# Six projection banks, the gate in the output's bank, and a causal mask added by TensorE in a mixer

## Chip, cores and metric

One core of one Trainium2 chip runs the whole program. The metric is the device time of one execution in microseconds (us). TensorE (PE), VectorE (DVE), ScalarE (ACT), GpSimd (POOL) and SyncE (SP, which issues the DMAs) each run their own program and meet at semaphores.

## What is computed

The input is 8 sequences of 512 tokens with 128 features. First comes a mixer, then two layers of windowed attention and feed-forward. The change lies in the mixer:

```python
x = inp.reshape(B, T, H, ch)                       # 16 heads of 8 channels
logA = einsum(W_logA, x)[..., 0] + b_logA[:, 0]
XBC = silu(einsum(W_XBC, x) + b_XBC)               # X: 8, Bm: 64, Cm: 64 a head
cum = cumsum(swapaxes(logA, 1, 2), axis=-1)
diff = cum[..., :, None] - cum[..., None, :]
A_ss = where(causal, exp(where(causal, diff, 0.0)), 0.0)
G = einsum('bihn,bjhn->bhij', Cm, Bm)
Y = einsum('bhij,bjhc->bihc', A_ss * G, X)
gate = einsum('hoc,bthc->btho', W_gate, x) + b_gate
return (gate * Y).reshape(B, T, D) @ W_out.T + b_out
# caller: x = x + mixer(layernorm(x)); a second layernorm feeds the layers
```

## The kernel before

The mixer takes one sequence s after the other. A sequence is cut into NT = 4 chunks of 128 tokens. Inside a chunk the product with the decays is made in full (`products`, `differences`, `intra`); what earlier chunks bring comes over a state (transposes Bt of B, sums of states dS, transposes sT, `inter`). There is no planner: each engine's order is written out by hand in its `body(s, before, after)`, where `before` and `after` say that there is a sequence on that side, and parts of sequences s - 1, s and s + 1 are interleaved. `has(engine, counter, s, k)` waits until k events of a counter have come in sequence s.

TensorE's body begins with 16 projections of 32 rows each (`ROUNDS`: B0 B2 B4 B6 B1 B3 B5 B7, then the same of C; pair p stands in row group p // 2). Between them it puts intra of the last batch of s - 1 (after the fourth), X, three inter of s - 1 and the output projection of s - 1, and the gate comes last (L379 to L400). These results take turns in four of the eight PSUM banks, psP and psG (`held`, L141 to L151); psD holds the differences of two heads, psG also the products of two heads, psY the sum of intra, psI what inter, the norms' transposes, log_a and the output need. `ring_wait_free` waits for whoever reads the bank's former content (`read_by`).

Then come eight steps k, two heads each. `products(k)` (L418) puts B times C of two heads into psG, `differences(k + 1)` (L434) puts cum_i - cum_j of the next two into psD, out of rows of_i and of_j: bf16 rows that twelve DMAs of SP spread per sequence (L257 to L262) after VectorE has split cum in three parts (L711 to L720). ScalarE takes the exponential (decay, L531), VectorE multiplies it with the product (AG, L744), GpSimd sets what is not causal to zero (L586), and intra (L310) multiplies by X, four heads at a time. Between them stand chunk_sums (L402: the banks "start" and "fade"), the parts of the states (`states`, L326), the transposes for the norms (`turn_first` at k = 4, `turn_second` at k = 1), and log_a at k = 5. ScalarE evicts Bt at L551 and the projections with silu at L517 (it loads another function table where silu and exp change). VectorE computes both norms, the running sum (cumulate, L627), the gate (L737), `combine` and `add_output` (L634 to L660). GpSimd's select:

```python
ag = AG[:, h % (2 * HQ), :].rearrange("p (c i) -> p c i", i=P)
pool.affine_select(ag, ag, pattern=[[0, NT], [1, P]], compare_op=ALU.is_ge, fill=0.0, base=0,
                   channel_multiplier=-1).then_inc(causal_done[1], 1)
```

## Time and profile before

| | |
|---|---|
| runs | 1231.99, 1244.12, 1245.26 us; median 1244.12 |
| profiled execution | 1247.12 us |
| its span, mean granted TensorE clock | 1245.4 us, 0.913 |
| PE busy | 1076.3 us (86%) |
| DVE, ACT, POOL busy | 907.1 (73%), 758.9 (61%), 608.0 us (49%) |

The span goes from the first to the last instruction of one execution. Busy times are sums over an engine; matmuls are pipelined and the ends of their rows are modelled, so the time from one start to the next says more of a group's cost than its length. The granted clock is 1.0 at 2.4 GHz and 0.5 at 1.2 GHz; a value between is a mean over both. An arrow in brackets names the idle time before an instruction and what ended it.

### The profile page before, as it was taken

The numbers are of one execution on the slowest core, as the hardware profiler recorded it, in microseconds if no ns is written. First come the engines' busy times: TensorE is split into PE (matmuls) and PEld (weight loads), VectorE is DVE, ScalarE is ACT, GpSimd is POOL, SyncE is SP. The second block draws the span as 40 slices with busy tenths as digits, with TensorE's granted clock in tenths as the row PEclk, the third lists the DMA queues.
The fourth block names the chain that finished last, engine by engine and source line by source line (L and its number), as shares of the span: only waits on it lengthen the run. The fifth ranks groups of instructions, "written<-read, shape, count | busy, mean of one in ns | idle before, by whom it ended". The sixth has DMA issues, their size and how long they took to land.

```text
span 1245.4 us, 30703 instructions
## 1 busy us (share of the span) xinstructions
PE 1076.3 (86%) x10976; PEld 751.1 (60%) x10976; DVE 907.1 (73%) x1676; ACT 758.9 (61%) x1347; POOL 608.0 (49%) x440
## 2 busy tenths in 40 slices
PE   5989899898998567888988998998998998998875
PEld 2655646465565445666666666666666666666642
DVE  3645545655466479898898898898889889889821
ACT  4655445555457146777677677678668668668541
POOL 1312314223132257757666666666766766666600
PEclk9879767888689869999999999999999999999985
DMA  3200000000000021010010010011011011111000
GB/s 112 92 4 5 0 3 0 3 3 0 3 0 4 13 83 23 14 27 14 21 26 16 18 26 22 14 28 22 15 27 31 21 26 30 24 22 31 23 10 8
DMA packets 20941, 26.95 MB, mean 22 GB/s; under 512 B 3276, under 2 KB 13068, under 8 KB 20492
## 3 DMA queue, kind: packets, MB, share of 16 engines
q1 hardware_dynamic: 20876, 26.08, 8.3%
q8 instruction: 41, 0.67, 0.2%
q14 instruction: 24, 0.20, 0.0%
HBM read 8.28 MB, written 2.10 MB: 8 GB/s over the span
## 4 chain that ended last, share of the span: by engine, by line
PE 23%; DVE 16%; issue 14%; ACT 9%; POOL 2%; DVEq 1%; ACTq 0%; POOLq 0%
PE f_bank L996 8%; PE f_bank L1006 4%; DVE f_by_cos L1427 3%; DVE f_ssq L1436 2%; PE f_bank L1092 2%; PE f_bank L1138 2%; DVE f_top L1475 2%; ACT f_probs L1236 2%; ACT L1236 1%; ACT L1208 1%; PE f_bank L1116 1%; ACT f_V_here L1229 1%; DVE f_by_sin L1432 1%; DVE f_by_sin L1431 1%; DVE f_o_tok L1462 1%
## 5 line engine op out<-in xcount | busy, mean ns | idle before, releaser
L1303 POOL TENSOR_TENSOR f_qk_n<-f_by_cos,f_by_sin 128x512 f32<-128x512 f32 x128 | 162.9, 1273 | 231.6 <-DVE f_by_sin L1432 179.3
L1307 POOL TENSOR_TENSOR f_rnorm<-f_ssq_c,f_half_neg 128x16 f32<-128x16 f32 x64 | 186.6, 2916 | 7.0
L996 PE MATMUL f_bank<-f_wqkv_part,f_hT_part 128*128 128x512 f32 x576 | 152.2, 410 | 26.6 <-DVE f_hT_part L1349 23.8
L586 POOL TENSOR_SCALAR_AFFINE_SELECT m_AG<-m_AG 128x512 f32<-128x512 f32 x128 | 85.6, 688 | 153.7 <-DVE m_AG L744 153.7
L744 DVE TENSOR_TENSOR m_AG<-m_G,m_decay 128x512 f32<-128x512 f32 x128 | 82.2, 683 | 97.6 <-PE m_G L430 97.5
L1427 DVE TENSOR_TENSOR f_by_cos<-f_qk,f_cos_t 128x512 f32<-128x512 f32 x128 | 134.1, 1047 | 12.6 <-ACT f_qk L1221 11.5
L996 PEld LDWEIGHTS f_bank<-f_wqkv_part,f_hT_part 128*128 128x128 f32 x576 | 106.9, 193 | 58.2 <-issue 26.7
L1311 POOL TENSOR_TENSOR f_qk_n<-f_qk_n,f_rnorm 128x1024 f32<-128x1024 f32 x64 | 121.8, 1904 | 6.6
L1221 ACT ACTIVATE f_qk<-f_bank 128x512 f32<-128x512 f32 x128 | 76.0, 593 | 77.6 <-PE f_bank L996 75.9
L996 PE MATMUL f_bank<-f_h2n_part,f_w1s_part 128*128 128x512 f32 (+1 forms) x288 | 94.8, 439 | 22.1 <-ACT f_hid L1208 17.6
L1475 DVE TENSOR_REDUCE f_top<-f_bank 128x4 f32<-128x512 f32 x128 | 87.6, 684 | 27.6 <-PE f_bank L1138 27.1
L1477 DVE TENSOR_TENSOR f_less<-f_bank,f_top 128x512 f32<-128x512 f32 x128 | 88.5, 692 | 4.4
L531 ACT ACTIVATE m_decay<-m_diff 128x512 f32<-128x512 f32 x128 | 69.3, 595 | 36.5 <-PE m_diff L444 36.2
L569 POOL TENSOR_TENSOR m_rstd<-m_var_eps,m_half_neg 128x4 f32<-128x4 f32 x16 | 16.2, 1012 | 153.6 <-DVE m_var_eps L618 152.8
L386 PE MATMUL m_ring<-m_xnT,m_w_whole 32*128 32x512 f32 x144 | 83.3, 796 | 8.7 <-DVE m_state L693 6.5
L430 PE MATMUL m_G<-m_CT,m_BT 64*128 64x128 f32 x1024 | 86.3, 315 | 3.1 <-DVE m_AG L744 3.1
L1245 ACT ACTIVATE f_PT<-f_bank 128x512 f32<-128x512 f32 x128 | 70.5, 611 | 29.5 <-PE f_bank L1092 29.5
L1436 DVE TENSOR_REDUCE f_ssq<-f_sq 128x8 f32<-128x512 f32 x128 | 86.4, 675 | 0.0
L430 PEld LDWEIGHTS m_G<-m_CT,m_BT 64*128 64x128 f32 x1024 | 73.2, 216 | 18.7 <-issue 18.2
L1236 ACT ACTIVATE f_probs<-f_less 128x512 f32<-128x512 f32 x128 | 76.1, 632 | 8.3 <-DVE f_less L1477 7.8
L1092 PE MATMUL f_bank<-const,f_probs 128*128 128x128 f32 x512 | 73.2, 287 | 8.8 <-ACT f_probs L1236 8.8
L1223 ACT ACTIVATE f_sq<-f_bank 128x512 f32<-128x512 f32 x128 | 76.3, 596 | 0.0
(159 smaller groups left out, 2472.6 us busy)
## 6 DMA issues: line engine op xcount, KB each, us to landing
f_V_prev<-f_V_here SPq DMA_DIRECT2D x112, 130.0 KB, 2.3
f_w<-wf SPq DMA_DIRECT2D x2, 1557.0 KB, 6.8
X<-x SPq DMA_DIRECT2D x8, 256.0 KB, 2.7
out<-X SPq DMA_DIRECT2D x8, 256.0 KB, 2.3
m_w_whole<-wm SPq DMA_DIRECT2D x1, 1096.0 KB, 7.2
const<-consts SPq DMA_DIRECT2D x1, 816.0 KB, 4.4
m_of_i<-m_cum_parts SPq DMA_DIRECT2D x48, 8.0 KB
m_of_j<-m_cum_parts SPq DMA_DIRECT2D x48, 8.0 KB
```

The lines of the kernel that those rows point to most:

```text
L430: mm = pe.matmul(psG[e][:, cols], BT[r, p, cols], CT[r, p, cols], start=True, stop=True)
L586: pool.affine_select(ag, ag, pattern=[[0, NT], [1, P]], compare_op=ALU.is_ge, fill=0.0, base=0, channel_multiplier=-1).then_inc(causal_don ...
L996: mm = pe.matmul(out, stationary(a), moving(b), start=(i == 0), stop=(i == 2))
L1092: mm = pe.transpose(psS[e][:, p * P:(p + 1) * P], probs[:, e * 4 + p, :], ident)
L1236: act.activation(probs[:, h, :], less[:, h, :], ACT.Exp).then_inc(probs_done[0], 1)
L1303: pool.tensor_tensor(qk_n[:, part], by_cos[:, part], by_sin[:, part], ALU.add).then_inc(rot_done[0], 1)
L1307: pool.tensor_tensor(rnorm[:, :], ssq_c[:, :], half_neg[:, :], ALU.pow).then_inc(rnorm_done[0], 1)
L1311: pool.tensor_tensor(heads, heads, rnorm[:, :].unsqueeze(2).broadcast_to([P, 2 * HEADS, DH]), ALU.mult).then_inc(unit_done[0], 1)
L1427: dve.tensor_tensor(c, x, cos_t[:, G[0], u, i, :].unsqueeze(1).broadcast_to([P, HEADS, DH]), ALU.mult).then_inc(cos_done[0], 1)
L1436: dve.tensor_reduce(ssq[:, i * HEADS:(i + 1) * HEADS], sq[:, i, :].rearrange("p (h d) -> p h d", d=DH), AX.X, ALU.add).then_inc(ssq_done[0 ...
L1475: dve.tensor_reduce(top[:, h], scores, AX.X, ALU.max).then_inc(top_done[0], 1)
L1477: dve.tensor_tensor(less[:, h, :], scores, top[:, h].unsqueeze(2).broadcast_to([P, 4, P]), ALU.subtract).then_inc(less_done[0], 1)
```

## The change

It keeps what is computed. In words:

- Banks: projections, X, transposes and states take turns in six banks (psP, psD, psG); their order over the banks is written out. The gate leaves the ring and is put into psY, the bank of intra's sum, behind a wait for combine (mix_done), with a counter gate_full; intra of batch 0 waits for gate_done.
- Order on TensorE: B0 B2 B4 B6, intra of s - 1, B1 B3, X, B5 B7 C0 C2, three inter, C4 C6 C1 C3 C5 C7, output, gate. Then differences(0), products(0), Bt0, Bt1; the chunk sums at k = 1, Bt at k = 2 and 3, sums of states at k = 4, transposes of states at k = 6, turn_first at 5, log_a at 6, turn_second at 7, intra at k = 3, 5, 7.
- Mask: ahead of a pair's differences four matmuls of a bf16 identity quarter (64 x 64) with a bf16 mask (64 x 512, 0 or -1e30) write both banks of psD with start=True; the differences are added to them. GpSimd's selection and its counter go, and intra waits for VectorE's ag_done. GpSimd's sum x_plus stands at k = 3, the roots at k = 0 and 2.
- Order on VectorE: the third part of cum behind X's bias, the first norm of s + 1 ahead of combine, the second norm of s - 1 spread over the time from the gate to k = 4, the states at k = 5 and 6, the running sum at k = 7. On ScalarE: squares at k = 0, start and fade at k = 1, Bt at k = 0, 2, 3.

The core of the diff (turn_B, sums_of_states, turn_states, fade_x, run_states and take_states are the branches of the old `states` under names of their own; project takes the projections by name; residual is x_plus):

```diff
+        ident_b = sb("m_ident_b", [P, P], BF16)
+        causal_b = sb("m_causal_b", [P, NS + P], BF16)
...
-        ring_banks = psP + psG
-        projections = [k + str(p) for k, p in ROUNDS]
...
+        ring_banks = psP + psD + psG
+        later = [f"Bt{i}" for i in range(2)] + ["start", "fade"] + [f"Bt{i}" for i in range(2, 6)] + ["dS0", "dS1", "sT0", "sT1"]
+        held = [["B0", "X", "C5"] + later[0::2], ["B2", "B5", "C7"] + later[1::2], ["B4", "B7", "C6", "D0"],
+                ["B6", "C0", "C1", "D1"], ["B1", "C2", "C3", "G0"], ["B3", "C4", "G1"]]
+        place = {name: (b, u) for b in range(6) for u, name in enumerate(held[b])}
+        uses = [len(names) - (names[-1][0] in "DG") for names in held]
+        ring_full = [sem(f"m_ring_full{b}") for b in range(6)]
...
+        read_by |= {"G0": (ag_done, MH - 1), "G1": (ag_done, MH), "D0": (decay_done, MH - 1), "D1": (decay_done, MH)}
         read_by |= {f"Bt{i}": (bt_done, i + 1) for i in range(6)}
...
-                has(pe, xT2_done, s - 1, 0)
+                has(pe, x1_done, s - 2)
...
-            def turn_second(s):
+            def turn_second(s, after):
                 has(pe, x1_done, s)
+                if after:
+                    has(pe, la_done, s + 2)
...
-                has(pe, causal_done, s, HQ * b + HQ)
+                has(pe, ag_done, s, HQ * b + HQ)
                 if b == 0:
                     has(pe, xs_done, s)
-                    has(pe, mix_done, s, 0)
+                    has(pe, gate_done, s)
...
                         has(pe, la_done, s + 1)
-                    else:
-                        has(pe, xT2_done, s, 0)
+                    has(pe, xT2_done, s, 0)
...
+                project("B0 B2 B4 B6")
+                if before:
+                    intra(BATCHES - 1, s - 1)
+                project("B1 B3")
+                bank = ring_wait_free(pe, "X", s)
+                for t in range(NT):
+                    mm = pe.matmul(bank[:, t * P:(t + 1) * P], xnT[:, t * P:(t + 1) * P],
+                                   w_rest[:, W_X - W_SPLIT:W_X - W_SPLIT + D], start=True, stop=True)
+                filled(mm, "X")
+                project("B5 B7 C0 C2")
+                if before:
+                    for c in range(NT - 1):
+                        inter(c, s - 1, True)
+                project("C4 C6 C1 C3 C5 C7")
+                if before:
+                    project_out(s - 1)
+                has(pe, mix_done, s, 0)
+                pe.matmul(psY[:, :], w_whole[:, W_G:W_G + D], xnT[:, :], start=True, stop=True).then_inc(gate_full[1], 1)
...
                     if k == 0:
                         pe.wait_ge(ones_done, 64)
                         has(pe, rows_done, s)
-                    has(pe, decay_done, s, 2 * k)
+                        ring_wait_free(pe, "D0", s)
+                        ring_wait_free(pe, "D1", s)
+                        pe.nop(nofuse=True)
+                        pe.wait_ge(converted, 4)
+                    else:
+                        pe.wait_ge(converted, 4)
+                        has(pe, decay_done, s, 2 * k)
+                    for e in range(2):
+                        r = slice(NS * e, NS * e + NS)
+                        for half in range(2):
+                            pe.matmul(psD[e][NS * half:NS * half + NS, :], ident_b[r, r],
+                                      causal_b[r, NS - NS * half:NS - NS * half + P].unsqueeze(1)
+                                      .broadcast_to([NS, NT, P]), start=True, stop=False, skip_group_check=True)
                     for c in range(NT):
                         cols = slice(c * P, (c + 1) * P)
                         for e in range(2):
                             r, p = slice(NS * e, NS * e + 6), ORDER[2 * k + e] // 2
-                            mm = pe.matmul(psD[e][:, cols], of_j[r, p, cols], of_i[r, p, cols], start=True, stop=True)
+                            mm = pe.matmul(psD[e][:, cols], of_j[r, p, cols], of_i[r, p, cols], start=False, stop=True,
+                                           skip_group_check=True)
                             if c == NT - 1:
                                 mm.then_inc(diff_full[1], 1)
 
...
                 differences(0)
+                products(0)
+                turn_B(0, s)
+                turn_B(1, s)
                 for k in range(MH // 2):
...
-                    if k == 0:
-                        chunk_sums()
+                    if k:
+                        products(k)
                     if k + 1 < MH // 2:
                         differences(k + 1)
-                    if before and k == TURN_AT:
-                        turn_second(s - 1)
+                    if k == 1:
+                        chunk_sums()
+                    if k in (2, 3):
+                        turn_B(2 * k - 2, s)
+                        turn_B(2 * k - 1, s)
+                    if k == 4:
+                        sums_of_states(0, s)
+                        sums_of_states(1, s)
+                    if k == 6:
+                        turn_states(0, s)
+                        turn_states(1, s)
                     if after and k == TURN1_AT:
                         turn_first(s + 1)
                     if after and k == LOG_A_AT:
                         log_a_of(s + 1)
-                    states(2 * k, s)
-                    states(2 * k + 1, s)
-                    if k and k % 2 == 0:
-                        intra(k // 2 - 1, s)
+                    if before and k == TURN_AT:
+                        turn_second(s - 1, after)
+                    if k in (3, 5, 7):
+                        intra((k - 3) // 2, s)
...
+                act.activation(ident_b[:, :], cst[:, C_ID:C_ID + P], ACT.Copy).then_inc(converted, 1)
+                act.activation(causal_b[:, :], cst[:, C_CAUSAL:C_CAUSAL + NS + P], ACT.Copy).then_inc(converted, 1)
...
-                    if k == 0:
+                    if k == 1:
                         bank = ring_wait_full(act, "start", s)
...
-                    if before and k == TURN_AT:
-                        second_norm(s - 1)
-                    if after and k == 1:
+                    if k in (0, 2, 3):
+                        for n in ((0, 1), (), (2, 3), (4, 5))[k]:
+                            bank = ring_wait_full(act, f"Bt{n}", s)
+                            has(act, delta_done, s, 0)
+                            act.activation(B_tok[:, n // 2, (n % 2) * 512:(n % 2) * 512 + 512], bank[:, :],
+                                           ACT.Copy).then_inc(bt_done[1], 1)
...
+                    if after and k == 0:
                         squares(s + 1)
...
-                    for n in (2 * k - 2, 2 * k - 1):
-                        if 0 <= n < 6:
-                            bank = ring_wait_full(act, f"Bt{n}", s)
-                            has(act, delta_done, s, 0)
-                            act.activation(B_tok[:, n // 2, (n % 2) * 512:(n % 2) * 512 + 512], bank[:, :],
-                                           ACT.Copy).then_inc(bt_done[1], 1)
+                    if before and k == TURN_AT:
+                        second_norm(s - 1)
...
-                    for h in (2 * k, 2 * k + 1):
-                        has(pool, ag_done, s, h + 1)
-                        pool.nop(nofuse=True)
-                        ag = AG[:, h % (2 * HQ), :].rearrange("p (c i) -> p c i", i=P)
-                        pool.affine_select(ag, ag, pattern=[[0, NT], [1, P]], compare_op=ALU.is_ge, fill=0.0, base=0,
-                                           channel_multiplier=-1).then_inc(causal_done[1], 1)
-                    if after and k == 2:
+                    if after and k == 0:
                         inverse_root(0, s + 1)
+                    if before and k == 2:
+                        inverse_root(1, s - 1)
+                    if k == 3:
+                        residual()
...
-                has(dve, part_done, s, 2)
-                dve.tensor_tensor(rest2[:, :], rest1[:, :], part2[:, :], ALU.subtract).then_inc(rest_done[1], 1)
-                has(dve, rest_done, s, 2)
-                dve.tensor_copy(cum_parts[64:64 + MH, :], rest2[:, :]).then_inc(part_done[1], 1)
...
-                if before:
-                    combine(s - 1, 0)
-                    combine(s - 1, 1)
-                if before:
-                    add_output(s - 1)
+                has(dve, part_done, s, 2)
+                dve.tensor_tensor(rest2[:, :], rest1[:, :], part2[:, :], ALU.subtract).then_inc(rest_done[1], 1)
+                has(dve, rest_done, s, 2)
+                dve.tensor_copy(cum_parts[64:64 + MH, :], rest2[:, :]).then_inc(part_done[1], 1)
                 if after:
                     dve.wait_ge(s_x, (s + 2) * 16)
                     norm(0, s + 1, 0)
                     norm(0, s + 1, 1)
-                bank = ring_wait_full(dve, "gate", s)
+                if before:
+                    combine(s - 1, 0)
+                    combine(s - 1, 1)
+                    add_output(s - 1)
+                has(dve, gate_full, s)
                 has(dve, mix_done, s, 0)
-                dve.tensor_scalar(gate[:, :], bank[:, :], w_rest[:, W_BG - W_SPLIT:W_BG - W_SPLIT + 1], None,
...
+                if before:
+                    has(dve, x1_done, s - 1)
+                    norm(1, s - 1, 0)
...
                     if before and k == 0:
+                        second_squares(s - 1)
+                    if after and k == 1:
+                        norm(0, s + 1, 2)
+                    if k == 2:
+                        fade_x(s)
+                    if before and k == 2:
+                        norm(1, s - 1, 2)
+                    if after and k == 3:
+                        norm(0, s + 1, 3)
+                    if before and k == 4:
                         norm(1, s - 1, 3)
-                    states(2 * k, s)
-                    states(2 * k + 1, s)
-                    if after:
-                        if 2 <= k < 4:
-                            norm(0, s + 1, k)
-                        if k == LOG_A_AT + 1:
-                            cumulate(s + 1)
+                    if k == 5:
+                        run_states(s)
+                    if k == 6:
+                        take_states(s)
+                    if after and k == 7:
+                        cumulate(s + 1)
```

## Rows read from the trace of the kernel before

**Rows 1.** Two stretches; busy us (instructions) per engine, mean granted clock, DMA.

```profile
0.00:436.00 436.00, 373.02 (x3912) 234.07 (x3912) 230.90 (x400) 221.56 (x379) 119.48 (x168) 0.83 0.06 17
436.00:1245.40 809.40, 703.30 (x7064) 517.00 (x7064) 676.16 (x1276) 537.36 (x968) 488.52 (x272) 0.96 0.10 24
```

**Rows 2.** Stretches, one per sequence: PE, PEld, DVE, ACT, POOL, clock, DMA, GB/s.

```profile
57.10:110.10 53.00, 47.12 (x491) 30.26 (x489) 28.70 (x51) 27.62 (x47) 14.51 (x19) 0.81 0.01 4
...
161.54:218.41 56.87, 53.73 (x492) 32.75 (x490) 28.97 (x51) 27.45 (x47) 14.53 (x19) 0.70 0.01 2
...
218.41:268.66 50.25, 44.23 (x491) 28.73 (x489) 28.83 (x51) 27.61 (x47) 14.51 (x19) 0.86 0.01 2
...
375.34:433.34 58.00, 42.46 (x577) 27.86 (x575) 33.78 (x59) 26.39 (x45) 15.07 (x21) 0.93 0.01 3
```

**Rows 3.** Timeline of TensorE, sequence 4, stretch A; start us, us, line, count, [idle before].

```profile
218.41 1.12 PE L386 MATMUL m_ring<-m_xnT,m_w_whole 32*128 32x512 f32 x2
...
220.49 0.69 PE L386 MATMUL m_ring<-m_xnT,m_w_whole 32*128 32x512 f32 x1 [0.96 <-DVE m_state L693]
...
221.63 1.08 PE L320 MATMUL m_Y<-m_AG,m_x_spread 128*32 128x128 f32 x32
...
226.44 1.12 PE L386 MATMUL m_ring<-m_xnT,m_w_whole 32*128 32x512 f32 x2
...
227.49 0.67 PE L369 MATMUL m_I<-m_CT,m_state 128*32 128x128 f32 x16
...
232.30 1.16 PE L302 MATMUL m_I<-m_w_rest,m_y_gated 128*128 128x128 f32 x8
...
234.45 1.13 PE L400 MATMUL m_ring<-m_xnT,m_w_whole 128*128 128x512 f32 x2
...
235.50 0.40 PE L444 MATMUL m_diff<-m_of_i,m_of_j 6*128 6x128 bf16 x8
```

**Rows 4.** Timeline of the other engines in the same stretch.

```profile
218.62 1.28 ACT L517 ACT_TABLE_LOAD   x1 [1.48 <-PE m_G L430]
...
218.85 1.25 DVE L744 TENSOR_TENSOR m_AG<-m_G,m_decay 128x512 f32<-128x512 f32 x2
...
221.16 0.63 SPq L261 DMA_DIRECT2D m_of_i<-m_cum_parts  x1
...
228.78 0.64 SPq L262 DMA_DIRECT2D m_of_j<-m_cum_parts  x1
...
229.90 0.69 ACT L517 ACTIVATE m_CT<-m_ring,m_w_rest 128x512 f32<-128x512 f32 x1 [2.17 <-PE m_I L369]
...
230.48 1.26 ACT L517 ACTIVATE m_CT<-m_G,m_w_rest 128x512 f32<-128x512 f32 x2
```

**Rows 5.** Timeline of TensorE and ScalarE, first part of stretch B.

```profile
235.83 1.16 PE L430 MATMUL m_G<-m_CT,m_BT 64*128 64x128 f32 x16
...
240.21 0.18 PE L413 MATMUL m_ring<-m_heads_b,m_cum_parts 80*128 80x16 bf16 x1 [2.89 <-DVE m_gate L737]
...
247.70 1.07 ACT L551 ACTIVATE m_B_tok<-m_ring 128x512 f32<-128x512 f32 x2
...
248.34 1.97 PE L334 MATMUL m_ring<-const,m_BT 128*128 128x128 f32 x8 [1.80 <-ACT m_B_tok L551]
```

**Rows 6.** Stretches of 4 us, TensorE alone: busy us, granted clock, DMA.

```profile
164.00:168.00 4.00, 4.00 (x42) 0.67 0.03 8
...
248.00:252.00 4.00, 3.66 (x24) 0.50 0.00 0
...
396.00:400.00 4.00, 2.94 (x36) 1.00 0.01 4
```

**Rows 7.** Timeline of TensorE in the last sequence: its gaps.

```profile
395.27 0.18 PE L413 MATMUL m_ring<-m_heads_b,m_cum_parts 80*128 80x16 bf16 x1 [1.04 <-DVE m_gate L737]
...
400.12 1.15 PE L334 MATMUL m_ring<-const,m_BT 128*128 128x128 f32 x8 [1.18 <-ACT m_B_tok L551]
...
418.99 1.08 PE L320 MATMUL m_Y<-m_AG,m_x_spread 128*32 128x128 f32 x32 [2.18 <-POOL m_AG L586]
```

More of the change, by code:

```diff
@@ L275, in _ @@
             credit(pe, "pe")
-            for b in range(4):
+            for b in range(6):
                 pe.sem_inc(ring_full[b], uses[b])
@@ new lines, in turn_B, with sums_of_states @@
+            def turn_B(n, s):
+                bank = ring_wait_free(pe, f"Bt{n}", s)
+                for q in range(4):
+                    p = (n % 2) * 4 + q
+                    mm = pe.transpose(bank[:, q * P:(q + 1) * P], BT[:, p, (n // 2) * P:(n // 2 + 1) * P], ident)
+                filled(mm, f"Bt{n}")
+            def sums_of_states(n, s):
+                has(pe, xf_done, s)
+                has(pe, bt_done, s, 4 + 2 * n)
+                bank = ring_wait_free(pe, f"dS{n}", s)
+                for c in ((0, 1), (2,))[n]:
+                    at = (c % 2) * 2 * P
+                    for g in range(HQ):
+                        mm = pe.matmul(bank[32 * g:32 * g + 32, at:at + 2 * P], x_fade[:, c, 32 * g:32 * g + 32],
+                                       B_tok[:, c, g * 2 * P:(g + 1) * 2 * P], start=True, stop=True)
+                filled(mm, f"dS{n}")
@@ L359, in inter, with turn_states @@
+            def turn_states(n, s):
+                has(pe, delta_done, s, 2 + n)
+                bank = ring_wait_free(pe, f"sT{n}", s)
+                for c in ((0, 1), (2,))[n]:
+                    for q in range(2):
+                        at = (c % 2) * 2 * P + q * P
+                        mm = pe.transpose(bank[:, at:at + P], state_T[:, c, q * P:(q + 1) * P], ident)
+                filled(mm, f"sT{n}")
             def inter(c, s, after):
@@ L375, in first @@
             def first():
-                turn_first(0)
+                turn_norm(0, 0)
                 log_a_of(0)
@@ L759, in last @@
                 add_output(NB - 1)
+                has(dve, x1_done, NB - 1)
+                norm(1, NB - 1, 0)
+                second_squares(NB - 1)
+                norm(1, NB - 1, 2)
                 norm(1, NB - 1, 3)
```

132 lines of the change are left out of this document (38 added, 94 removed).

## Prediction

> **What bounds the kernel now.** I read the stretches first. The program has two parts: the mixer, up to 436 us, and the layers, 809 us that the diff does not touch [rows 1]. In the mixer each sequence takes 50.3 to 56.9 us on TensorE, and the six middle ones, from 57.10 to 375.34, average 53.0 us; VectorE and ScalarE are busy for some 29 and 28 us of each, GpSimd for 14.5 [rows 2]. TensorE is busy for 44 to 54 us, so it sets the pace, but part of that is half clock: the mean granted clock is 0.86 in the fifth sequence (s = 4) and 0.70 in the fourth. GpSimd, whose work the mask was, is no bound; only its latency can matter.
>
> Next the timeline of TensorE over sequence 4. I call A the stretch from its first projection to the first differences, and B the rest. A runs from 218.41 to 235.50, 17.1 us, all at full clock; its one gap is 0.96 us, where B2 waits for the state read-out of the sequence before [rows 3]. A pair of projections takes 1.05 us from start to start (226.44 to the next inter), three together 1.14 (220.49 to 221.63), a single one 1.1: those in different row groups run together, so the order wastes TensorE where it issues them singly or in twos [rows 3]. The ScalarE rows show the other limit of A: a silu costs 0.63 in a row, and the first of the C half starts only at 229.90, after inter, 11.5 us after B0 [rows 4]. B, 33.2 us, has three gaps: 2.89 us for the gate's read-out (VectorE reads it only behind two norms), 1.80 for the B_tok evictions, and a small 0.34 that is not shown [rows 5]. Last the clock: after the 2.89 us gap it is at 0.5, that is 1.2 GHz of 2.4, still at 248 to 252 [rows 6]. In sequence 3 it falls at the start of A (0.67 in 164 to 168), just after the 0.96 gap. In the last sequence gaps of 1.04 and about 1.2 us leave it at 1.00, though TensorE is busy only 2.94 of 4 us [rows 6, 7].
>
> **A after the change**, counted from B0's start, at full clock. Four projections in four row groups take 1.1 together, intra 1.0, B1 and B3 1.1, X 1.1: 4.3 [rows 3]. The single B0 and the 0.96 gap disappear: six banks are to be had, and the state read-out comes a pair earlier, in k = 6. ScalarE loads its table at the last product (1.28), so the first silu is at about 1.3, and at 0.63 each the fifth (B1), whose bank C2 takes, ends at 4.5 [rows 4]. B5 B7 C0 C2 then end at 5.6, where before they took three steps, and three inters of 0.6 at 7.4 (the row's 0.67 holds the tail of its last). ScalarE begins the C half at 7.5 instead of 11.5 and ends at 12.6. C1 and C3 wait for the evictions of C0 and C2, so the last projections end at 10.3; VectorE's four combining operations need 2.4 (229.90 to 232.30) and end at 10, hidden. Output 1.1 and gate 1.05 bring TensorE to 12.5 [rows 3, 4]. The gate now waits for mix_done, which is over by then, and is queued ahead of differences(0); it frees a ring bank but no time.
>
> The twelve row DMAs are the third chain of A. cumulate moves from k = 6 to k = 7, behind the last products on VectorE, but B0 no longer runs ahead of the read-out: the first row DMA can be issued at 2.2 where it was at 2.75. The issues take 8.3 us from the first to the end of the last (221.16 to 229.42) [rows 4]. The third part now stands behind X's bias, ready at 6.2, and SyncE reaches it at 7.7, so that move costs nothing; with another 1.5 us of lateness it would. Landing is not shown, because nobody waited: between 0 and 6.1 us (229.42 to 235.50). I take 2.3, nearer to the short end, as a small transfer; the rows are in at about 13, and A is 13.1, which is 4.0 less.
>
> **B after the change.** Of the old 33.2 us, 5.0 are gaps. A mean clock of 0.86 over 50.25 us is 14.1 us at half clock; without the 1.8 us gap that lies in it, 12.3 of work, which is 6.1 too long. That leaves 22.0 of TensorE work at full clock [rows 2, 3, 5]. Added are the masks: 32 matmuls a sequence, 256 in all, four ahead of each pair's differences, 64 x 512 bf16. No row has one. The nearest is a pair's differences: eight bf16 matmuls, two row groups at once, so a stream of 512 columns, in 0.33 (235.50 to 235.83) [rows 3, 5]. Column strips overlap as well: intra's 32 instructions of four strips last 1.08 [rows 3]. So four quarters together cost 0.33 a pair, 2.6 a sequence, which I take. One after another each costs at most the gate's pass of 512 columns, 1.05 / 4 = 0.26: 1.05 a pair. A gain is excluded, since it is work added in order on TensorE. The Trainium skill (TensorEngine Tiling (Array Packing), Tiling Modes) speaks against the change: switching to another tile mode drains TensorE, and each pair now enters and leaves a 64 x 64 mode. No row isolates a drain; if it cost 0.1 us, an estimate, the total would rise by 13 us.
>
> The old gaps go: the gate has its own bank, so the chunk sums wait for nothing and stand in k = 1; Bt0 and Bt1 come first, with the k = 0 fill. New waits take their place. The loop is now: ScalarE's decays (1.1 a pair), then mask and differences (0.65), then decays again; behind the decays ScalarE has the Bt evictions (1.1 for two, k = 0, 2, 3) and squares (0.6, a pass of the same size) [rows 5]. Working it through pair by pair, with VectorE's products at 1.25 a pair [rows 4], TensorE waits 0.2 to 0.65 us in six places up to k = 4, 3.6 in all; from k = 4 it is busy throughout, VectorE's added norms and states (up to 1.8 in a pair) hidden beneath it. Both turns and log_a move to k = 5 to 7; the second waits for log_a, which ends half a product before. B is 22.0 + 2.6 + 3.6 = 28.2. Removing the 128 selections of GpSimd gives time only where intra waits for them: in the last sequence, 2.18 us, of which TensorE would wait some 0.9 for VectorE anyway [rows 7].
>
> **Sum.** A sequence at full clock is 13.1 + 28.2 = 41.3. For half clock the bounds are 0 and the old 6.1 a sequence; since no planned gap passes 0.7 us and gaps of 1.0 to 1.2 left the clock alone [rows 6, 7], I take 1.7: 43.0. Six middle sequences: 6 x (43.0 - 53.0) = -60. The last: A -4.0, masks +2.6, gaps about equal, the selection -1.3: -3. The first, with nothing before it and its weights arriving: A shorter, masks and waits added, -1. The layers: 0. In all -64 from the profiled 1247.1 (the kernel's span is 1245.4): 1183 us. The profiled execution is 3 above the median of the runs, well inside their spread of 13, so I leave it. Own range: 1165 (no half clock, drains nil) to 1200.
>
> **Rivals.** The quarters do not overlap: +0.72 x 64 = +46, 1228. The strips of intra and the row groups of the projections speak against it; 1 in 10. The clock falls in the first pairs of B as before, since TensorE is idle a quarter of k = 0 to 3: 4.4 more a sequence, 7 of them, +30, 1213. The 248 row speaks for it, the 396 row against; 16 in 100. The rows land late: at the long bound A grows by 3, +21, 1204; 6 in 100. No real change: the loop decays, mask, differences is slower than I count, by 8 us a sequence, 1.0 a pair, and gives all back; 1238; 5 in 100. The other side: the clock stays at half from A through B, as it does through A in sequence 3 while TensorE is busy throughout. Then 11.5 + 24.6 of work double, +32 a sequence against 41.3 (the waits vanish beneath it): above 1380. It turns slower than before once more than about 23 us of a sequence are at half clock; before it was 14 to 34. 4 in 100.
>
> **How the numbers follow.** The forecast's own range has 55 in 100, and 4 in 100 lie below 1165. 1163 to 1222 takes in the half clock and the late rows and leaves out serial quarters, no change and slower. What this kernel's measurement can tell from no change is about 1%, 12 us. Faster by more than that: 55 + 4 + 16 + 6 + 7 of the serial case = 88; within it 8; slower 4.
>
> **What would show it.** Mixer sequences near 43 us; A near 13 with four projections starting together and ScalarE's first C silu 7.5 us after B0; no gap above 0.7 us in B; a mask and its differences in 0.65 to 0.7; granted clock above 0.9 in the mixer; intra released by VectorE; the layers at 809. I am wrong if mask groups take about 1 us, if differences(0) waits for DMAs, or if the clock is at half in k = 0 to 3.

## Result and profile after

The changed kernel takes 1163.49 us (median of 4 runs, 1159.18 to 1168.39), the kernel before 1238.44 us in the runs beside it: ratio 0.9395, 95% interval 0.9318 to 0.9472. That is 75 us less, where 64 was forecast. The profiled executions lie 88 us apart (1247.12 and 1159.18), as the one before was longer than all its four runs and this one the shortest of its own four. The sum was made against the first, so its terms are held against the profile below. The ratios leave out executions more than 1.5% above the fastest of their kernel: five of eleven (1271 to 1281 us) in the run with the mask alone on the kernel before, and one of four (1215 us) in the run with VectorE's order alone.

First the stretches. The columns are as in [rows 1, 2]. The first row is the six middle sequences of the changed kernel, from one silu table load to the one six later; the second the layers.

```profile
53.52:294.16 240.64, 223.42 (x3154) 146.96 (x3150) 168.78 (x303) 160.87 (x282) 19.59 (x18) 1.00 0.01 3
345.20:1157.30 812.10, 703.31 (x7064) 517.01 (x7064) 676.22 (x1276) 537.84 (x968) 490.58 (x281) 0.96 0.10 24
```

The same two stretches of the kernel before:

```profile
57.34:376.54 319.20, 288.69 (x2936) 180.81 (x2935) 174.10 (x303) 165.12 (x282) 87.09 (x114) 0.80 0.01 2
433.30:1245.40 812.10, 703.30 (x7064) 517.00 (x7064) 676.16 (x1276) 537.39 (x969) 490.11 (x281) 0.96 0.10 24
```

The layers take 812.10 us in both. All of the difference lies in the mixer, here divided at ScalarE's loads of the silu table: 3.8 us in the first sequence (its end moves from 57.34 to 53.52), 78.6 in the six middle sequences (53.2 to 40.1 us each), 5.7 in the last (376.54 to 433.30, now 294.16 to 345.20). TensorE's clock, 0.80 of full in the middle before, is 1.00 now. The six sequences before were not alike: four took 50.3 to 53.0 us, and two took 56.8 us (161.76 to 218.62 and 319.70 to 376.54), in which nearly all of A ran at half clock.

TensorE's timeline over stretch A of sequence 4, answering [rows 3]:

```profile
213.29 0.70 PE L384 MATMUL m_ring<-m_xnT,m_w_whole 32*128 32x512 f32 x2
213.31 0.70 PE L384 MATMUL m_diff<-m_xnT,m_w_whole 32*128 32x512 f32 x2
...
214.37 1.08 PE L318 MATMUL m_Y<-m_AG,m_x_spread 128*32 128x128 f32 x32
...
218.59 1.57 PE L363 MATMUL m_I<-m_CT,m_state 128*32 128x128 f32 x48
...
223.32 1.16 PE L298 MATMUL m_I<-m_w_rest,m_y_gated 128*128 128x128 f32 x8 [0.43 <-DVE m_y_gated L674]
224.31 1.02 PE L403 MATMUL m_Y<-m_xnT,m_w_whole 128*128 128x512 f32 x2
225.26 0.41 PE L452 MATMUL m_diff<-m_causal_b,m_ident_b 64*64 64x512 bf16 x4
```

And the other engines there, answering [rows 4]:

```profile
213.11 1.28 ACT L546 ACT_TABLE_LOAD   x1
...
220.36 0.69 ACT L546 ACTIVATE m_CT<-m_diff,m_w_rest 128x512 f32<-128x512 f32 x1
...
222.51 0.64 SPq L258 DMA_DIRECT2D m_of_j<-m_cum_parts  x1
```

The four first projections start together and take 1.08 (213.29 to 214.37). ScalarE's C half starts 7.1 us after B0; before it was 11.5. A lasts 12.0 us (213.29 to 225.26) instead of 17.1. The old gap of 0.96 is gone. One gap is left in it, 0.43 us for VectorE's gated sum. The row DMAs, which the prediction let end A at 13.1, are not waited for here; the first sequence shows when they land:

```profile
24.81 0.64 SPq L258 DMA_DIRECT2D m_of_j<-m_cum_parts  x1
```

```profile
26.81 0.41 PE L452 MATMUL m_diff<-m_causal_b,m_ident_b 64*64 64x512 bf16 x4 [0.55 <-DMA m_of_j<-m_cum_parts]
```

1.4 us after the last issue ends (24.81 + 0.64), TensorE can go on.

Stretch B, where [rows 5] had gaps of 2.89 and 1.80:

```profile
225.61 0.40 PE L459 MATMUL m_diff<-m_of_i,m_of_j 6*128 6x128 bf16 x8
225.93 1.16 PE L433 MATMUL m_G<-m_CT,m_BT 64*128 64x128 f32 x16
...
228.62 0.41 PE L452 MATMUL m_diff<-m_causal_b,m_ident_b 64*64 64x512 bf16 x4 [0.51 <-ACT m_decay L560]
...
229.55 1.16 PE L433 MATMUL m_G<-m_CT,m_BT 64*128 64x128 f32 x16 [0.19 <-DVE m_AG L771]
231.09 0.41 PE L452 MATMUL m_diff<-m_causal_b,m_ident_b 64*64 64x512 bf16 x4 [0.38 <-ACT m_decay L560]
...
234.09 0.41 PE L452 MATMUL m_diff<-m_causal_b,m_ident_b 64*64 64x512 bf16 x4 [0.58 <-ACT m_decay L560]
...
237.66 0.41 PE L452 MATMUL m_diff<-m_causal_b,m_ident_b 64*64 64x512 bf16 x4 [0.72 <-ACT m_decay L560]
```

A mask group costs 0.35 from its start to the next (225.26 to 225.61), mask and differences 0.67. Five waits remain, 2.4 us in all, four of them for ScalarE's decays; the longest, 0.72, is just over the 0.7 that was forecast as the most. From 238 on TensorE waits for nobody, and B ends with the next B0 at 253.13: 27.9 us. The clock stays up even where the waits are densest (columns as in [rows 6]):

```profile
228.00:232.00 4.00, 2.93 (x44) 1.00 0.00 0
232.00:236.00 4.00, 3.35 (x46) 1.00 0.00 0
```

### The profile page after: what moved, and what is told of

Read it like the earlier page. It is cut to its first block, busy times and chain, and to the rows that moved or that the text cites. A ratio compares the mean times of both kernels' runs of the same rounds, so it can differ in the third digit from the quotient of the medians.

```text
span 1157.3 us, 30929 instructions
## 1 busy us (share of the span) xinstructions
PE 1004.7 (87%) x11232; PEld 714.9 (62%) x11232; DVE 899.4 (78%) x1676; ACT 754.8 (65%) x1349; POOL 519.8 (45%) x312
## 4 chain that ended last, share of the span: by engine, by line
PE 25%; DVE 17%; issue 15%; ACT 10%; POOL 2%; DVEq 1%; ACTq 0%; POOLq 0%
PE f_bank L1036 8%; PE f_bank L1046 5%; DVE f_by_cos L1467 3%; DVE f_ssq L1476 2%; PE f_bank L1132 2%; PE f_bank L1178 2%; DVE f_top L1515 2%; ACT f_probs L1276 2%; ACT L1276 1%; ACT L1248 1%; PE f_bank L1156 1%; ACT f_V_here L1269 1%; DVE f_by_sin L1472 1%; DVE f_by_sin L1471 1%; DVE f_o_tok L1502 1%
## 5 line engine op out<-in xcount | busy, mean ns | idle before, releaser
L1467 DVE TENSOR_TENSOR f_by_cos<-f_qk,f_cos_t 128x512 f32<-128x512 f32 x128 | 134.0, 1047 | 12.6 <-ACT f_qk L1261 11.5
L433 PE MATMUL m_G<-m_CT,m_BT 64*128 64x128 f32 x1024 | 74.4, 284 | 2.2 <-DVE m_AG L771 1.8
L433 PEld LDWEIGHTS m_G<-m_CT,m_BT 64*128 64x128 f32 x1024 | 62.6, 187 | 18.6 <-issue 17.0
L1156 PE MATMUL f_bank<-f_V_prev,f_PT 128*64 128x65 f32 x1024 | 73.6, 225 | 0.4 <-issue 0.4
L1156 PE MATMUL f_bank<-f_V_here,f_PT 128*64 128x65 f32 x1024 | 73.6, 225 | 0.0
```

Source lines behind the costliest of these rows:

```text
L433: mm = pe.matmul(psG[e][:, cols], BT[r, p, cols], CT[r, p, cols], start=True, stop=True)
L1156: mm = pe.matmul(psV[e][r, p * (DH + 1):(p + 1) * (DH + 1)], PT[:, e * 4 + p, r], V[:, u, 2 * p + e, :], start=True, stop=True)
L1467: dve.tensor_tensor(c, x, cos_t[:, G[0], u, i, :].unsqueeze(1).broadcast_to([P, HEADS, DH]), ALU.mult).then_inc(cos_done[0], 1)
```

## Experiments

The theory had three parts: VectorE's order and the banks remove long gaps and with them the half clock; the packed projections shorten A; the mask is a price, not a gain. The rivals were that the mask's move is itself part of the gain, that the banks or the order bring nothing, and that gaps cost only their own length. A "period" below is the mean of the six middle sequences in the profiled execution: 53.2 us before, 40.1 us after. Whole times also carry what the first sequence's clock did, so small differences are read from the periods. A period comes from one execution.

**The mask back on GpSimd** (banks and order as changed):

```diff
-                    for e in range(2): ...            # the four mask matmuls
-                    ... start=False, stop=True, skip_group_check=True)
+                    ... start=True, stop=True)
-                has(pe, ag_done, s, HQ * b + HQ)
+                has(pe, causal_done, s, HQ * b + HQ)
+                        pool.affine_select(ag, ag, ...)   # per head, as before; the root of k = 0 moves to k = 1
```

> The changed kernel with its banks and its order, but the causal mask selected by GpSimd again (roots and x_plus behind it in GpSimd's queue). Theory: the mask on TensorE costs its 0.34 us a pair (a group of four starts 0.34 to 0.35 us before the next group in the profile after), 64 pairs, 22 us, and the selection would be hidden, as intra stands two pairs behind; only the last intra of a sequence would wait some 0.2 us. So about 20 us faster than the changed kernel, near 1143 us. Rival: taking GpSimd's 1.2 us a pair out of the way of intra is part of the gain; then this kernel is as slow as the changed one or slower, 1163 us or more.

Measured: 1155.41 us (1153.67 to 1156.17), 0.9316 of the kernel before (0.9261 to 0.9371): 8 us faster than the changed kernel, less than half of the 20 expected. The rival falls, since the mask's move to TensorE is no part of the gain; the theory's size falls too.

```profile
213.31 1.08 PE L319 MATMUL m_Y<-m_AG,m_x_spread 128*32 128x128 f32 x32 [0.58 <-POOL m_AG L609]
```

```profile
53.80:289.82 236.02, 215.14 (x2958) 148.28 (x2950) 174.87 (x303) 162.00 (x283) 95.64 (x116) 0.96 0.01 3
113.00:117.00 4.00, 3.71 (x31) 0.57 0.00 0
```

The first row is the last intra of the sequence before: it now waits 0.58 us for GpSimd. The others are the middle sequences and one stretch of 4 us. Each period lost 8 masks of 0.35, 2.8 us, but got only 0.8 shorter (39.3). Most of the rest is the clock: it falls around k = 2 to 3 in five of the six sequences (0.96 in each of the five, 1.00 in the sixth), some 17 us at half clock in all, which cost 8.5 us, or 1.4 a period. The waits are the smaller part. That for GpSimd is new, and those for VectorE in k = 1 and 2 are 0.53 and 0.55 us where one was 0.19, but waits for ScalarE go in exchange. Why the clock falls here is not shown. What differs is that TensorE has less work between its waits, and that the waits are others; the two were not tried apart.

**The mask groups doubled:**

```diff
-                    for e in range(2):
+                    for e in (0, 1, 0, 1):
```

> The changed kernel with every mask group written twice, the second over the first. Theory: the four quarters overlap and cost 0.34 us a pair wherever they stand, so the second group adds 64 x 0.34 = 22 us: near 1185 us. Rival: in the first four pairs TensorE waits anyway (2.4 us a sequence), so part is hidden and the sum is nearer to 10 us: 1173 us. If the quarters ran one after another, 67 us more.

Measured: 1171.49 us (1170.31 to 1176.20), 8 more than the changed kernel, not 22. The rows of one pair:

```profile
258.57 0.63 PE L452 MATMUL m_diff<-m_causal_b,m_ident_b 64*64 64x512 bf16 x8
259.13 0.40 PE L459 MATMUL m_diff<-m_of_i,m_of_j 6*128 6x128 bf16 x8
```

Eight matmuls cost 0.56, four 0.35: the second four add 0.21, which is 512 columns at 2.4 GHz once (512 / 2400 = 0.213). So the four quarters run side by side, and 0.14 of a group is a fixed part that a second group behind the first does not pay again. The period grows by 1.5 (41.6), close to 8 x 0.21 = 1.7; the waits of the first pairs come to 2.3 us where they were 2.4. The measured time is the one that the rival gave (1173), but not for its reason: hardly any of the added work is hidden in the waits. My unit was wrong, as I charged the fixed part twice.

**The mask alone on the kernel before** (old order, four banks, the same mask matmuls, no selection):

```diff
+                        pe.matmul(psD[e][NS * half:NS * half + NS, :], ident_b[r, r], causal_b..., start=True, stop=False)
-                has(pe, causal_done, s, HQ * b + HQ)
+                has(pe, ag_done, s, HQ * b + HQ)
```

> The kernel before, its order and its four banks, with the mask alone moved to TensorE as in the change. Theory: the mask costs TensorE 22 us and takes away only the last sequence's wait for GpSimd (about 1 us), since TensorE sets the pace: near 1258 us against 1238. Rival: the mask's move is a part of the gain by itself: under 1238 us.

Measured: ratio 1.0043 (1.0004 to 1.0081), some 5 us slower where 20 was expected. Its profiled execution (1275.20 us) was one in which half clock lasted unusually long, with three middle sequences of 60.6 us beside others of 52, and is not used for a size. What it does show is that the two long gaps are still there:

```profile
84.07 0.20 PE L414 MATMUL m_ring<-m_heads_b,m_cum_parts 80*128 80x16 bf16 x1 [2.55 <-DVE m_gate L747]
93.37 1.97 PE L335 MATMUL m_ring<-const,m_BT 128*128 128x128 f32 x8 [1.80 <-ACT m_B_tok L567]
```

The first gap is 0.34 shorter (2.89 to 2.55), which is the mask group that TensorE now does ahead of it: a part of the mask's cost lies in waits. That is one mask of eight, so it does not explain why 5 us was measured and not 20; the rest stays open. The mask by itself brings no gain, on either order.

**The gate read early, in the kernel before:**

```diff
                 if before:
                     add_output(s - 1)          # now without the second norm's sums
+                bank = ring_wait_full(dve, "gate", s)
+                dve.tensor_scalar(gate[:, :], bank[:, :], ...)
+                if before:
+                    second_norm(s - 1)         # sum, centring, squares, their sum
```

> The kernel before, but VectorE reads the gate ahead of the second norm's sums and of the next sequence's first norm's, where it read it behind both. Theory: TensorE's 2.89 us gap in each middle sequence is what puts the clock at half for some 12 us; read early, the gap falls under 1.5 us, the clock stays up, and a middle sequence gets shorter by about 1.4 (gap) + 6 (half clock): about 40 us in all, near 1197 us, and the granted clock of the mixer rises from 0.83 to over 0.93. Rival: only the gap's own time counts, the half clock comes back at other places: 10 us or less, near 1230 us.

Measured: 1240.13 us, ratio 0.9972 (0.9940 to 1.0003): nearly nothing, where 40 us were expected. The rival, that half clock comes back elsewhere, is what happened. TensorE's gaps in sequence 4, then the clock:

```profile
234.46 0.40 PE L444 MATMUL m_diff<-m_of_i,m_of_j 6*128 6x128 bf16 x8 [0.98 <-ACT m_decay L531]
...
238.62 1.40 PE L430 MATMUL m_G<-m_CT,m_BT 64*128 64x128 f32 x16 [2.59 <-DVE m_AG L748]
...
243.41 1.97 PE L334 MATMUL m_ring<-const,m_BT 128*128 128x128 f32 x8 [1.80 <-ACT m_B_tok L551]
```

```profile
242.00:246.00 4.00, 2.59 (x14) 0.50 0.00 0
```

The gap did not go, it moved: VectorE has both norms' sums to do between the output and its first products with the decays, and TensorE now waits 2.59 us for those products, besides 0.98 for ScalarE's decays. The gate's bank was only the first place where the lateness showed, and the clock fell as before. The period of this execution is 51.3, 1.9 less than 53.2, as no sequence in it runs nearly all of A at half clock, where two did before; the whole times of the two kernels do not differ beyond their interval, so this is not read as a gain. The next two runs follow from the moved gap.

**VectorE's order alone, in the kernel before** (old banks, projections and selection):

```diff
+                if after:
+                    norm(0, s + 1, 0); norm(0, s + 1, 1)       # ahead of combine
                 ... combine, add_output, gate ...
+                if before:
+                    norm(1, s - 1, 0)                          # rest at k = 0, 1, 2
-TURN_AT = 1
+TURN_AT = 3
                 ... GpSimd: inverse_root(1, s - 1) from the start to k = 1
```

> The kernel before with VectorE's order alone changed: the next sequence's first norm ahead of combine, gate right after the output's sum, the second norm spread over k = 0, 1, 2, its transpose at k = 3 instead of k = 1; old banks, old projection order, GpSimd's selection. Theory: this removes TensorE's long gaps in k = 0 (2.89, and 2.59 in the run with the gate read early), the clock stays up there, and a middle sequence gets 1.5 us (gap) and some 5 us (half clock) shorter: near 1200 us, with the granted clock of the mixer over 0.92. Rival: the 1.80 us wait for the B_tok evictions is enough to bring the clock down by itself: 1225 us or more.

Measured: 1196.34 us (1194.82 to 1215.17), ratio 0.9620 (0.9580 to 0.9660), as the theory said. The second norm's transposes on TensorE and its root on GpSimd had to move along with VectorE's sums. The middle sequences, and two stretches of k = 0 and 1:

```profile
56.91:323.51 266.60, 244.08 (x2936) 150.71 (x2935) 172.89 (x303) 162.94 (x282) 86.72 (x114) 0.96 0.01 3
```

```profile
252.00:256.00 4.00, 2.92 (x42) 1.00 0.00 0
256.00:260.00 4.00, 3.59 (x42) 1.00 0.00 0
```

The period is 44.4: 8.8 of the 13.1 us that the whole change takes off a period. Of the 8.8, up to 1.9 may be the two longer sequences of the execution before, as the run with the gate read early lost them too. The gaps left in B are 0.98 us for ScalarE's decays, 1.28 for its B_tok evictions and 0.41 for VectorE, and the clock stays up through all three. It falls in A, behind the 0.96 us gap that this kernel keeps:

```profile
235.87 0.86 PE L386 MATMUL m_ring<-m_xnT,m_w_whole 32*128 32x512 f32 x1 [0.96 <-DVE m_state L691]
```

```profile
236.00:238.00 2.00, 2.00 (x14) 0.57 0.02 4
238.00:240.00 2.00, 2.00 (x34) 0.58 0.05 12
```

A mean of 0.96 over 266.60 us is some 21 us at half clock, 1.8 us lost in a period. In the changed kernel that gap is gone and so is this half clock.

**The norm's block put back into the changed kernel:**

```diff
+                if before:
+                    norm(1, s - 1, 0); second_squares(s - 1); norm(1, s - 1, 2)
                 has(dve, gate_full, s)
                 ...                            # and gone from behind the gate, k = 0 and k = 2
```

> The changed kernel with the second norm's sums (sum, centring, squares, their sum: 3.2 us on VectorE) in one piece ahead of the gate's read, where they stood before; banks, mask and all else as changed. Theory: this block is what delayed the first products of the decays in the kernel before (in the run with the gate read early the wait went from the gate to VectorE's products, 0.98 and 2.59 us). Here it ends about 1.6 us after decay 0 is there, so TensorE waits 2 us more in k = 0, and the granted clock may fall for the next stretch: 14 us slower without a fall, up to 45 with one. Rival: VectorE has time between gate and products: under 5 us.

Measured: 1183.42 us (1181.68 to 1185.20), 20 more; the period is 43.2, 3.0 more.

```profile
245.97 1.72 PE L433 MATMUL m_G<-m_CT,m_BT 64*128 64x128 f32 x16 [1.43 <-DVE m_AG L773]
```

```profile
248.00:252.00 4.00, 4.00 (x39) 0.50 0.00 0
```

A gap of 1.43 us, and half clock for some 7 us behind it: the theory's mechanism, between its two sizes. It costs 3.0 us a period here, where VectorE's whole order gave 8.8 in the kernel before. The two are not the same block. Here only the second norm's sums came back (3.2 us on VectorE); the next sequence's first norm (another 1.5 us) stayed ahead of combine, so the gap is 1.43 and not 2.89.

**Four banks instead of six:**

```diff
-        ring_banks = psP + psD + psG
+        ring_banks = psP + psG
+        order = "B0 B2 B4 B6 B1 B3 X B5 B7 C0 C2 C4 C6 C1 C3 C5 C7".split()
+        held = [order[b::4] for b in range(4)]
```

> The changed kernel, its orders on all engines and its mask, with four banks in place of six: the projections take turns in psP and psG as before, psD holds differences alone. Theory: A (from B0 to the first mask, 12.0 us in the profile after) is set by how soon ScalarE's evictions free a bank for the projection four places on; worked through with 0.63 us an eviction, inter starts 1 us later and the last projection 2 us later, so A is near 14 us, in all about 15 us slower than the changed kernel, near 1178 us. Rival: the order brings the gain and the banks nothing, as ScalarE's 0.63 a silu sets A either way: within 3 us of 1163.

Measured: 1183.39 us (1181.09 to 1190.53), 20 more.

```profile
64.14:316.51 252.37, 238.24 (x3154) 155.70 (x3150) 169.89 (x303) 161.55 (x283) 19.59 (x18) 0.99 0.01 3
```

From a silu table load to the exponential's it is 14.7 us in most of these sequences, against 13.0, and the period is 42.1: 2.0 more, 1.7 of it in A, near the 2 expected. In the middle that is 12 us, and the rival (within 3 us) falls. In this execution another 10.6 us lie in the first sequence, where the clock fell for some 25 us (the first of these table loads stands at 64.14 instead of 53.52); whether the four banks bring that about is not shown.

**C0 and C2 behind the inters again:**

```diff
-                project("B5 B7 C0 C2")
+                project("B5 B7")
+                # inter 0, C0, inter 1, C2, inter 2
```

> The changed kernel with C0 and C2 taken out of the group B5 B7 C0 C2 and put behind the first and the second inter, as before. Theory: each then costs TensorE a slot of 1.05 us alone and inter ends 2.1 us later, so ScalarE's C half starts 2 us later and A grows from 12.0 to some 14 us: about 14 us slower in all, near 1177. Rival: TensorE's 0.4 us gap and ScalarE's evictions behind it absorb it: under 5 us.

Measured: 1174.32 us (1172.56 to 1178.30), 11 more; table load to table load 14.8 against 13.0, period 41.9. That is 1.8 a sequence, as expected. TensorE has no gap left in A (the 0.43 is gone), so what sets it is TensorE's own time: two projections in slots of their own, 1.05 us each, less that gap. ScalarE's C half starts 9.3 us after B0 instead of 7.1, but TensorE is not seen to wait for it.

**VectorE late in k = 1, by two and by four operations:**

```diff
+                    if k == 1:
+                        for i in range(2):      # 4 in the other run
+                            dve.tensor_tensor(spare[:, :], gate[:, :], gate[:, :], ALU.mult)
```

> The changed kernel with two further VectorE operations of 128x512 (results unused) ahead of the products of k = 1 in every sequence: these come 1.4 us later, and TensorE waits 1.3 us more in one piece ahead of products(2). Theory: gaps of 1.0 to 1.2 us left the clock alone in the kernel before, so only the wait counts: 8 x 1.3 = 10 us, near 1174 us, with the mixer's granted clock as in the changed kernel (0.97). Rival: the stretch up to k = 3, where TensorE already waits 2.4 us in small pieces, is at the edge, and this is enough to bring the clock down in most sequences: 1190 us or more.

> The same with four operations: 2.8 us later, one gap of some 2.7 us in a sequence. Theory: a gap of this size (2.89 in the kernel before) brings the clock to half for what follows, so a sequence pays 2.7 for the gap and 4 to 6 for the half clock: 55 to 70 us, near 1225 us, the mixer's clock under 0.90. Rival: only the gap's own time counts: 22 us, near 1185, clock unchanged.

Measured: 1176.57 us with two, 1193.00 with four: 13 and 30 more. Two operations, TensorE's gap and the clock after it:

```profile
246.99 1.16 PE L435 MATMUL m_G<-m_CT,m_BT 64*128 64x128 f32 x16 [1.11 <-DVE m_AG L778]
```

```profile
249.00:251.00 2.00, 2.00 (x10) 0.50 0.00 0
```

Four operations:

```profile
257.91 2.08 PE L435 MATMUL m_G<-m_CT,m_BT 64*128 64x128 f32 x16 [2.56 <-DVE m_AG L778]
```

```profile
258.00:262.00 4.00, 4.00 (x33) 0.50 0.00 0
262.00:264.00 2.00, 2.00 (x15) 0.50 0.00 0
```

Both times lie between theory and rival, the first near the theory, the second near the rival. A gap of 2.56 us brings half clock for over six us in this sequence, as the theory said; yet a period grows only by 4.6, of which 2.6 is gap. Half clock costs 2 us net and not 4 to 6: 6.5 us of it lose about 3.2, and the waits of 0.58 and 0.72 behind it are gone. A gap of 1.11 us, on top of the small waits ahead of it, did not leave the clock alone, as the theory had it: the middle's mean fell from 1.00 to 0.94, and the period grew by 2.0. So with two operations the time came near the theory's by luck: the wait and the half clock together, less the waits that went, make what the theory put down to the wait alone.

**ScalarE's squares behind the decays of k = 1:**

```diff
-                    if after and k == 0:
+                    if after and k == 1:          # ahead of start and fade
                         squares(s + 1)
```

> The changed kernel with ScalarE's squares of the next sequence's first norm behind the decays of k = 1 where they stood ahead of them; all else as changed. Theory: TensorE's wait for ScalarE's decays in k = 0 to 1 (0.51 and 0.38 us) is a chain through ScalarE, in which squares takes 0.5; behind the decays of k = 1 it delays start and fade, for which nobody waits, so half a microsecond a sequence is saved: 2 to 4 us, near 1160. Rival: the decays of k = 2 then come as much later, no change.

Measured: 1157.39 us (1155.79 to 1158.86), 6 less by the medians, 3 by the profiled executions; period 39.7, 0.4 less. TensorE's waits of 0.38 and 0.58 us for the decays of k = 1 and 2 become 0.20 for ScalarE and 0.45 for VectorE, so the chain through ScalarE set a part of them.

**A version that beats both:** selection on GpSimd, squares at k = 1, and

```diff
-                if before:
-                    intra(BATCHES - 1, s - 1)
                 project("B1 B3")
+                if before:
+                    intra(BATCHES - 1, s - 1)
```

> The changed kernel with GpSimd's selection (as in the run with the selection alone, 1155 us), with squares behind the decays of k = 1, and with the last intra of the sequence before behind B1 and B3. Theory: the 0.58 us wait of that intra for GpSimd goes (7 x 0.58 = 4), squares gives 2 to 4, and the stretches at half clock around k = 2 to 3 (1.7 us each in some sequences) get rarer: near 1145 us. Rival: intra later delays X and ScalarE's evictions by 1 us, and A takes back what B gives: 1153 us or more.

Measured: 1145.18 us (1142.61 to 1151.56), ratio 0.9272 (0.9203 to 0.9341), 18 us under the changed kernel, as forecast.

```profile
53.36:280.42 227.06, 209.09 (x2960) 145.96 (x2954) 175.21 (x303) 161.34 (x282) 95.59 (x116) 0.98 0.01 3
```

The period is 37.8, 1.5 less than with the selection alone. Squares accounts for 0.4 of it by the run before this; intra's wait was 0.58; the clock's mean rose from 0.96 to 0.98. These three parts were not measured apart here.

## Why the prediction was right, and where it was not

- **What bounds, and where the time goes.** Right: all in the mixer, in TensorE's gaps, its half clock and the packing of A; the layers did not move. A gain of over 1% was given 88 in 100. The time, 1163.49, lies half a microsecond inside the range of 1163 to 1222 and below the forecast's own lower bound of 1165, to which only 4 in 100 were given; that it is inside is luck. The sum was too cautious by 11 us against the medians, by 24 against the profiled execution.
- **A: 13.1 forecast, 12.0 measured.** The chain that went through ScalarE was sized well (C half at 7.5, measured 7.1; TensorE 12.5, measured 12.0). The mis-sized term is the landing of the row DMAs: 2.3 us was taken, the first sequence shows 1.4, and the last issue ended 9.9 us after B0 (222.51 + 0.64) instead of 10.5. By an estimate from these the rows were in at 11.3, so they did not set A.
- **B: 28.2 forecast, 27.9 measured.** The mask group is 0.35 where 0.33 was taken, and a quarter in series is excluded by the doubled groups. The waits came to 2.4 in five places where 3.6 in six was worked out. The other work, taken as 22.0, comes out as 22.7 (27.9 less 8 x 0.35 and 2.4), so two misses partly cancel. The Trainium skill says of tile modes that switching drains TensorE (TensorEngine Tiling (Array Packing), Tiling Modes), and gives the tiles as independent. The second agrees here: the quarters run side by side. The first is in line with the 0.14 us fixed for a group of masks, though no run separates a drain from other fixed costs. The prediction's 0.1 us for a drain had no row behind it. As a group costs 0.35 with all that is fixed in it, against 0.33 in the sum, the extra 13 us did not appear.
- **Half clock: 1.7 forecast, 0 measured.** With A and the waits this is the missing part: 43.0 was forecast for a period, 39.8 is measured from B0 to B0 in sequence 4. The six middle sequences gave 78.6 where 60 stood, 19 of the 24 us; the first and the last give the rest (3.8 and 5.7, where 1 and 3 stood).
- **The step that failed is the cause of the old gap.** I wrote that the gaps go because "the gate has its own bank, so the chunk sums wait for nothing". The run with the gate read early shows the wait moving on to VectorE's first products, 2.59 us. (The 0.98 us beside it is a wait for ScalarE's decays, which the run with VectorE's order alone still has.) It is VectorE's block of norm sums that had to go, which the change does too and which I had counted only as "hidden beneath". The run with VectorE's order alone gives about two thirds of the gain (8.8 of 13.1 us a period; 48 us of the whole time), with the gate still in its old bank. The run with a part of the block put back into the changed kernel brings back a gap and half clock although the gate has its own bank. The sum came out near because both parts were in the change, which was luck as far as this reason goes.
- **Gaps and clock.** That "gaps of 1.0 to 1.2 left the clock alone" was read from one sequence, while sequence 3 had half clock just behind a gap of 0.96 in the prediction's own rows. The run with two late operations has a gap of 1.11 and half clock 2 us later, and that with VectorE's order alone 0.57 behind a gap of 0.96. The same gap of 0.96 in the kernel before was followed by a clock of 1.00 in sequence 4 and by half clock through nearly all of A in sequence 3. So a gap's length alone did not decide it. That the clock is up in the changed kernel is right, the reason too simple.
- **The mask as a price.** Right in sign: with GpSimd's selection the changed kernel is 8 us faster. But 2.8 us of TensorE's work a sequence, taken away, gave 0.8, where nothing in my sum would have held it back. The rest went into half clock, some 1.4, and into waits.
- **Rivals.** Serial quarters are excluded; late rows and no real change did not occur. The clock rival did not come true, though one gap of 1.1 us more would have been enough for a part of it. Two prices were added up a little low: serial quarters come to 1229 and not 1228, and the rows at the long bound lengthen A by 3.5 us and not 3, 1208 and not 1204. Neither touches the chances.

Open: why the clock falls in some sequences and not in others at the same gap, in the run with the selection and in the kernel before; what the gate's own bank brings by itself; and how much of the last sequence's 5.7 us is the selection. None was tried apart.

## What to carry to other kernels

When an engine waits for a reader of a buffer, look at what stands ahead of that reader in its queue and at who else waits for the same block. Here an earlier read only moved the wait; spreading the block removed it. Price a gap of TensorE together with the clock behind it, but net of the small waits that half clock swallows, and look at more than one sequence. And test a helper that moves work onto the bounding engine apart from the reordering around it: here it cost 8 us of the 83 that the rest gained.

## What the runs showed of the hardware

- Four 64 x 64 matmuls of 512 bf16 columns, in two row and two column halves and two banks, took 0.35 us, and four more behind them 0.21 us, which is one stream of 512 columns at 2.4 GHz.
- With the masks taken from TensorE and the selection on GpSimd, stretches of 4 us showed a clock of 0.57 that the changed kernel does not show; less work on the engine went with a lower clock.
- Behind the same 0.96 us gap the granted clock was 1.00 in one sequence of the kernel before and 0.50 for some 28 us in another.
- Half clock behind a gap cost less than the work it slowed: with a gap of 2.56 us and 6.5 us at 1.2 GHz, a period grew by 4.6, not by 2.6 + 3.2.
- The last of twelve row DMAs of 8 KB was in 1.4 us after its issue had ended, in the first sequence.
